# A relational graph layer with slice attention on one core: four steps of the per-tile pipeline at other places of its period

## The chip, the cores and the metric

One core of a Trainium2 chip runs the whole program. The time is the device time of one execution in microseconds (us); the figures are medians over runs. The engines are named as the profile names them: PE is TensorE (PEld its weight loads), DVE VectorE, ACT ScalarE, POOL GpSimd, SP SyncE. All data are float32.

## The reference

Two residual layers over x of 12500 nodes and 256 features, with 212500 edges sorted by target:

```python
edge_index = jnp.stack([src, dst])
x = x + gnn(layernorm(x), weight, sl_w, sl_b, edge_index, edge_type, 12500)
x = x + ffn(layernorm(x)[None], W_fx, ..., temperature)[0]

# gnn: a message for each edge by its type (8 types), mean over a node's edges
hW = jnp.einsum('nd,rde->rne', h, weight)
m = segment_sum(hW[edge_type, src], dst)
return h @ sl_w.T + sl_b + m / maximum(deg, 1)

# ffn: attention over 64 slices in each of 8 heads
slice_weights = softmax((x_mid @ W_slice + b_slice) / temp)      # x_mid = x @ W_x + b_x
slice_token = einsum('bhnc,bhng->bhgc', fx_mid, slice_weights) / (slice_norm + 1e-5)
out_slice = attention(slice_token @ W_q, slice_token @ W_k, slice_token @ W_v)
out_x = einsum('bhgc,bhng->bhnc', out_slice, slice_weights)
return out_x @ W_out + b_out
```

## The kernel before

The nodes are cut into 98 tiles of 128. The program has four stages: `prepare` (normalise x into a table in HBM, turn the edge lists into index and key columns), `main_pass`, `token_stage` (the small attention over slices) and `output_pass` (one product of the stored slice weights with the mixed tokens for each tile, and the residual).

`main_pass` is the stage that the change touches. It runs 98 periods, in 14 turns of 7 (`TPT`); turns 2 to 13 are a loop, so each engine jumps back once in 7 periods. A period handles 17 chunks (`CPT`) of 128 edges. For each chunk c:

- POOL gathers the 128 source rows of the table with an indirect DMA into `rows[:, c, :]` (L1114). It waits until the chunk at the same place of the period before has been multiplied (`summed`), so it may be up to 17 chunks ahead.
- PE multiplies these rows with a one-hot matrix `spot` (L1287, four matmuls in the profile), which gives the sums by edge type and target for 12 neighbouring nodes, in one of 3 PSUM banks (`BANKS`). Chunk 0 of a period waits for the add of chunk 15 of the period before, chunk 1 for that of chunk 16, the others for the add three or more back.
- DVE adds the result into the ring `acc` at an offset that it reads from a register (L1210). It also builds the one-hot matrices for the next period, in four batches behind chunks 4, 8, 12 and 16 (`BATCH`, L1190).

Beside the chunks run the steps of the tiles, in a software pipeline that is written out by hand. `beside(i, k)` gives for a period the tiles one to four places back, with an offset of -17, 0, 17 and 34, and a step with the number n of a tile is issued in the place c of the period in which offset + c = n. So S_XN = 22 means place 5 of the period in which the tile's offset is 17. Within a place, PE issues the chunk's matmuls first, then for each of the tiles, nearest first, its messages and steps. DVE issues the tiles' steps first, then the chunk's add, then the build; ACT has its steps alone. In words, a tile's steps are:

- S_HT, S_HTC, S_OWN, S_OWNADD: transpose the normalised row of the node, copy it (ACT), multiply it with the self-loop weights (L823, into `p_x`), add it to x (L699, DVE).
- messages (places 1, 4, 7 and 11, L1302): 32 matmuls a tile of `acc` with the relation weights, into `p_acc`.
- S_DEG, S_XS, S_STATS, S_AGGR, S_STD, S_XN: degree, new x (L714), its mean and variance (DVE), the deviation (ACT, L765 and L768), the normalised x in `xn` (L727, DVE).
- S_XT, S_XTC, S_LG, S_ADD, S_MIN, S_EXP: transpose xn (L830), copy (ACT), the slice logits (L842), bias (L736), minimum (L740), exponentials (ACT, L786).
- S_INV, S_SW, S_SUM: reciprocal, the slice weights `sw` (L755), their sum (L760), all DVE.
- S_TOK (L849, PE): products of `sw` with `xn` into the token sums. S_SWT (L864, PE): transposes of `sw`. S_SWTC (L794, ACT): their copy into `sx`. S_OUT is read nowhere.

SP stores `sx` to HBM (L691) as soon as the copy is made, and behind that loads x and table row of the next period's tile (L684, L685). ACT clears the part of `acc` that a tile has used (L1140) in place 16, behind its steps, and then makes an index list (L1133). `p_x` is one PSUM bank that the transposes and the own products share. The end of the pass, the last four tiles, is written out as a list of steps.

Of the kernel before, what the change touches and what calls it, by code (L numbers as in the profile page):

```python
# [23 lines left out]
CPT = -(-E // N)  # L24
# [49 lines left out]
def program(nc, x, src, dst, typ, w_rel, sl_w, sl_b, w_fx, b_fx, w_x, b_x, w_slice, b_slice,  # L74
# [7 lines left out]
    with ExitStack() as whole:  # L82
# [26 lines left out]
        with ExitStack() as graph:  # L109
            acc = sb(graph, "acc", [P, PLANES, RING + LOC])  # L110
            idx = sb(graph, "a_idx", [P, TPT, CPT], U32)
            srcs = sb(graph, "srcs", [P, CHUNKS])
            keys = sb(graph, "keys", [P, CHUNKS])
            w_sb = sb(graph, "w_sb", [P, DH, R, MW])
            start_row = sb(graph, "start_row", [1, CHUNKS], I32)
            flag = sb(graph, "flag", [1, 1], I32)
            bfull = sb(graph, "bfull", [P, HG])
            wxs = sb(graph, "wxs", [P, DH, HG])
            slT = sb(graph, "slT", [P, DH, D])
            with ExitStack() as scope:  # L120
                prepare(nc, scope, sb, ps, sem, passed, x, src, dst, typ, w_rel, sl_w, sl_b, w_x, b_x, w_slice,
                        b_slice, temp, table, starts, ident, ones, acc, idx, srcs, keys, w_sb, start_row, flag,
                        bfull, wxs, slT)
            release()
            with ExitStack() as scope:
                main_pass(nc, scope, sb, ps, sem, passed, x, dst, typ, table, sums, mid, ident, ones, acc, idx,
                          srcs, keys, w_sb, start_row, flag, bfull, wxs, slT, tok, tok_sum)
            release()
# [410 lines left out]
def main_pass(nc, scope, sb, ps, sem, passed, x, dst, typ, table, sums, mid, ident, ones, acc, idx,  # L539
# [105 lines left out]
    tok_ok = sem("s_tok_ok")  # L645


    S_HT, S_HTC, S_OWN, S_OWNADD = 10 - CPT, 11 - CPT, 13 - CPT, 14 - CPT
    S_DEG, S_XS, S_STATS, S_AGGR, S_STD, S_XN = 14, 15, 16, 17, 18, 22
    S_XT, S_XTC, S_LG, S_ADD, S_MIN, S_EXP = 23, 24, 26, 28, 29, 30  # L650
    S_INV, S_REAL, S_SW, S_SUM, S_TOK, S_SWT, S_SWTC, S_OUT = 35, 36, 37, 39, 43, 47, 48, 50
    STEPS = 3 * CPT
    MSG = (1, 4, 7, 11)

# [934 lines left out]
```

## Time and profile before

| | us |
|---|---|
| median of 3 runs | 2517.38 |
| lowest, highest | 2515.28, 2518.66 |
| the profiled execution | 2525.44 |
| its span | 2523.4 |

| engine | busy us | share of the span | instructions |
|---|---|---|---|
| PE | 2283.7 | 90% | 13306 |
| PEld | 1973.6 | 78% | 13306 |
| POOL | 1684.3 | 67% | 1797 |
| DVE | 1335.0 | 53% | 3689 |
| ACT | 696.4 | 28% | 2400 |

The mean granted clock of TensorE is 0.982 of full speed. The busy share is an average over stages; idle time of an engine is counted apart, with what ended it (the releaser, behind "<-"). "Issue" is a wait for nothing that the profile shows. POOL's busy time is that of its gather instructions; the time that it needs between two of them is in their idle time.

### The profile page before, as it was taken

To read this page: it belongs to the slowest core of one execution; us is meant where nothing else is said; L and a number is where in the kernel's file an instruction comes from. 1 tells how busy PE (TensorE), PEld (TensorE's weight loads), DVE (VectorE), ACT (ScalarE), POOL (GpSimd) and SP (SyncE) were. 2 spreads that over 40 slices of the span, in tenths; PEclk is the share of its full clock that TensorE was granted. 3 is DMA by queue.
4 is the path that set the end of the run, shared out by engine and by line. 5 is a ranking of instruction groups with operands and counts; after the bars stand their busy time and mean duration, and the time that the engine had idled before them with its cause. 6 is when DMAs were issued, how large, how long until landed. Compare 5 with 4: busy or idle time off the path is not lost. (4 is left out here: it accounts for less than half of the span.)

```text
span 2523.4 us, 50477 instructions
## 1 busy us (share of the span) xinstructions
PE 2283.7 (90%) x13306; PEld 1973.6 (78%) x13306; DVE 1335.0 (53%) x3689; ACT 696.4 (28%) x2400; POOL 1684.3 (67%) x1797
## 2 busy tenths in 40 slices
PE   1369999999999999999999999999999999998999
PEld 0258888888878888888788878888888888886888
DVE  5635555555555555555555556555555555552222
ACT  5602222223323323233233323333233233221000
POOL 0067777777777777777777777777777777750550
PEclk9999999999999999999999999999999999998899
DMA  8843444444444444444444444444444444443792
GB/s 255 256 120 114 126 133 136 134 135 137 136 136 135 131 132 136 138 136 137 135 137 135 136 138 136 137 137 135 126 135 137 137 137 136 136 107 131 279 375 76
DMA packets 169181, 372.18 MB, mean 147 GB/s; under 512 B 38098, under 2 KB 86363, under 8 KB 168861
## 3 DMA queue, kind: packets, MB, share of 16 engines
q0 software_dynamic: 79968, 218.47, 30.4%
q1 hardware_dynamic: 74781, 137.09, 16.0%
q10 hardware_dynamic: 14112, 12.85, 1.5%
q8 instruction: 140, 2.29, 0.4%
q14 instruction: 180, 1.47, 0.2%
HBM read 304.04 MB, written 64.23 MB: 146 GB/s over the span
## 5 line engine op out<-in xcount | busy, mean ns | idle before, releaser
L1114 POOL DMA_INDIRECT a_rows<-table,a_idx x1666 | 1609.1, 966 | 511.3 <-issue 366.3
L1287 PE MATMUL ap_chunk<-a_spot,a_rows 128*128 128x96 f32 x6664 | 928.4, 278 | 136.4 <-DVE acc L1210 66.6
L1287 PEld LDWEIGHTS ap_chunk<-a_spot,a_rows 128*128 128x128 f32 x6664 | 879.0, 195 | 210.4 <-DVE acc L1210 82.4
L1210 DVE TENSOR_TENSOR acc<-acc,ap_chunk 128x192 f32 x1666 | 586.5, 352 | 769.6 <-PE ap_chunk L1287 703.2
L1302 PE MATMUL ap_acc<-w_sb,acc 128*128 128x257 f32 x3136 | 777.0, 391 | 0.4 <-DVE s_sx L714 0.4
L1302 PEld LDWEIGHTS ap_acc<-w_sb,acc 128*128 128x128 f32 x3136 | 579.1, 195 | 71.0 <-issue 0.6
L786 ACT ACTIVATE s_ex<-s_lg,s_least 128x64 f32<-128x64 f32 x776 | 258.8, 335 | 155.7 <-DVE s_least L740 155.7
L777 ACT ACTIVATE s_hT<-sp_x 128x256 f32<-128x256 f32 x98 | 37.6, 384 | 712.9 <-PE sp_x L818 712.9
L1190 DVE TENSOR_TENSOR a_spot<-a_count,keys 128x384 f32<-128x384 f32 (+1 forms) x392 | 225.8, 577 | 1.1 <-issue 1.1
L849 PEld LDWEIGHTS sp_tok<-s_xn,s_sw 128*128 128x128 f32 x784 | 149.6, 191 | 64.3 <-issue 45.4
L849 PE MATMUL sp_tok<-s_xn,s_sw 128*128 128x256 f32 x784 | 187.0, 382 | 2.9 <-DVE s_sw L755 2.9
L842 PE MATMUL sp_lg<-wxs,s_xT 128*128 128x512 f32 x392 | 187.1, 600 | 0.0
L772 ACT ACTIVATE s_xT<-sp_x 128x256 f32<-128x256 f32 x98 | 37.7, 384 | 521.8 <-PE sp_x L830 517.3
L1140 ACT ACTIVATE acc<-acc 128x2048 f32<-128x2048 f32 x91 | 172.6, 1897 | 4.8 <-DVE s_deg L706 4.8
L1535 PE MATMUL op_o<-mix,o_sl 128*128 128x256 f32 x784 | 169.5, 379 | 0.3 <-PEq L1387 0.3
L1535 PEld LDWEIGHTS op_o<-mix,o_sl 128*128 128x128 f32 x784 | 148.9, 190 | 20.7 <-issue 0.5
L1524 POOL TENSOR_TENSOR o_sl<-o_sl,o_bo 128x256 f32<-128x256 f32 x98 | 70.0, 725 | 132.7 <-POOLq L1387 97.9
L786 ACT ACTIVATION_READ_ACCUMULATOR s_ex<-s_lg,s_least 128x1 f32 x776 | 144.9, 187 | 0.0
L1553 DVE TENSOR_TENSOR o_ot<-op_o,o_sl 128x256 f32<-128x256 f32 x98 | 41.6, 425 | 129.1 <-PE op_o L1535 125.2
L842 PEld LDWEIGHTS sp_lg<-wxs,s_xT 128*128 128x128 f32 x392 | 67.5, 192 | 47.1 <-issue 46.9
L823 PE MATMUL sp_x<-slT,s_hT 128*128 128x256 f32 x392 | 103.4, 386 | 0.0
L1093 POOL IOTA a_count<- 128x128 f32 x1 | 0.2, 237 | 125.0 <-POOLq L99 125.0
(167 smaller groups left out, 1272.0 us busy)
## 6 DMA issues: line engine op xcount, KB each, us to landing
mid<-s_sx SPq DMA_DIRECT2D x98, 384.0 KB, 2.9
o_sl<-mid SPq DMA_DIRECT2D x98, 384.0 KB, 14.2
a_rows<-table,a_idx POOLq DMA_INDIRECT x1666
p_x<-in_x SPq DMA_DIRECT2D x14, 896.0 KB
table<-p_hn SPq DMA_DIRECT2D x14, 896.0 KB, 8.5
s_bs<-in_x SPq DMA_DIRECT2D x98, 128.0 KB, 3.0
s_hrow<-table SPq DMA_DIRECT2D x98, 128.0 KB, 3.9
out<-o_ot ACTq DMA_DIRECT2D x98, 128.0 KB, 5.4
```

Source lines behind the costliest of these rows:

```text
L786: e = nc.scalar.activation(to_ex[:, h * G:(h + 1) * G], from_lg[:, h * G:(h + 1) * G], ACT.Exp, scale=-1.0, bias=from_least[:, h:h + 1], a ...
L823: e = nc.tensor.matmul(p_x[:, 0:D], hT[:, h, :], slT[:, h, :], start=(h == 0), stop=(h == DH - 1))
L842: e = nc.tensor.matmul(p_lg[:, :], xT[:, h, :], wxs[:, h, :], start=(h == 0), stop=(h == DH - 1))
L849: e = nc.tensor.matmul(p_tok[:, j, :], sw[:, j * P:(j + 1) * P], xn[:, k, :], start=(isinstance(t, int) and t == 0 and j % 2 == 0), stop=F ...
L1114: pool.indirect_dma_start(out=rows[:, c, :], out_offset=None, in_=table, in_offset=bass.IndirectOffsetOnAxis(ap=idx[:, k, c:c + 1], axis=0 ...
L1140: nc.scalar.activation(acc[:, :, slot(k)], acc[:, :, slot(k)], ACT.Copy, scale=0.0).then_inc(cleared, 1)
L1190: nc.vector.tensor_tensor(spot[:, c0:c1, :], count[:, 0:KEYS].rearrange("p (a n) -> p a n", a=1).to_broadcast((P, c1 - c0, KEYS)), keys[:, ...
L1210: nc.vector.tensor_tensor(a, a, p_chunk[:, c % BANKS, 0:KW].rearrange("p (a l) -> p a l", l=LOC), ALU.add).then_inc(added, 1)
L1287: e = nc.tensor.matmul(p_chunk[:, c % BANKS, h * KEYS:(h + 1) * KEYS], rows[:, c, h * P:(h + 1) * P], spot[:, c, :], start=True, stop=True)
L1302: e = nc.tensor.matmul(p_acc[:, 0:MW], acc[:, a, slot(k)], w_sb[:, a // R, a % R, 0:MW], start=(a == 0), stop=(a == PLANES - 1))
L1524: nc.gpsimd.tensor_tensor(x1, x1, bo[:, :], ALU.add).then_inc(xb_ok, 1)
L1535: m = nc.tensor.matmul(p_o[:, t % RING_O, 0:D], sl[:, k, j * P:(j + 1) * P], mix[:, j, :], start=(j == 0), stop=(j == 3))
```

## The change

Eight of the constants that say in which place a tile's step is issued change. Own products and own add go from 13 and 14 to 15 and 16 (of the period with offset -17); the normalising from 22 to 20; transposes and copy of xn from 23 and 24 to 24 and 25; the token products from 43 to 47; the transposes of the slice weights and their copy from 47 and 48 to 49 and 50. S_HT and S_HTC stay.

```diff
-    S_HT, S_HTC, S_OWN, S_OWNADD = 10 - CPT, 11 - CPT, 13 - CPT, 14 - CPT
-    S_DEG, S_XS, S_STATS, S_AGGR, S_STD, S_XN = 14, 15, 16, 17, 18, 22
-    S_XT, S_XTC, S_LG, S_ADD, S_MIN, S_EXP = 23, 24, 26, 28, 29, 30
-    S_INV, S_REAL, S_SW, S_SUM, S_TOK, S_SWT, S_SWTC, S_OUT = 35, 36, 37, 39, 43, 47, 48, 50
+    S_HT, S_HTC, S_OWN, S_OWNADD = 10 - CPT, 11 - CPT, 15 - CPT, 16 - CPT
+    S_DEG, S_XS, S_STATS, S_AGGR, S_STD, S_XN = 14, 15, 16, 17, 18, 20
+    S_XT, S_XTC, S_LG, S_ADD, S_MIN, S_EXP = 24, 25, 26, 28, 29, 30
+    S_INV, S_REAL, S_SW, S_SUM, S_TOK, S_SWT, S_SWTC, S_OUT = 35, 36, 37, 39, 47, 49, 50, 50
```

Every step stays in the same period of its tile, so the list of steps at the end is as it was, and no instruction is added or removed.

## Rows read from the trace of the kernel before

**Rows 1.** The page's groups: line, engine, tiles | busy us, mean ns | idle before

```profile
L1114 POOL DMA_INDIRECT a_rows<-table,a_idx x1666 | 1609.1, 966 | 511.3 <-issue 366.3
```

**Rows 2.** Waits: who waited for whom: us in total, times, longest

```profile
POOL a_rows L1114 <- issue: 366.3, 1190, 4.1
...
POOL a_rows L1114 <- PE ap_chunk L1287: 142.3, 467, 0.3
...
PE ap_chunk L1287 <- DVE acc L1210: 66.6, 92, 1.4
...
PE ap_chunk L1287 <- DMA a_rows<-table,a_idx: 37.7, 30, 21.5
```

**Rows 3.** Timeline of POOL, first and last gather: start us, us, what [idle before]

```profile
137.14 1.17 POOL L1114 DMA_INDIRECT a_rows<-table,a_idx  x1 [4.11 <-issue]
...
2252.51 0.95 POOL L1114 DMA_INDIRECT a_rows<-table,a_idx  x1 [0.30 <-issue]
```

**Rows 4.** Timeline of POOL, two long gathers

```profile
955.51 1.41 POOL L1114 DMA_INDIRECT a_rows<-table,a_idx  x1 [0.30 <-issue]
...
1061.41 1.28 POOL L1114 DMA_INDIRECT a_rows<-table,a_idx  x1 [0.30 <-PE ap_chunk L1287]
```

**Rows 5.** Timeline of DVE at the same two places

```profile
955.10 0.41 DVE L727 TENSOR_SCALAR s_xn<-s_sx,s_mv,s_dev 128x256 f32<-128x256 f32 x1
955.42 0.68 DVE L760 TENSOR_TENSOR s_sw_sum<-s_sw_sum,s_sw 128x512 f32<-128x512 f32 x1
...
1061.17 0.69 DVE L755 TENSOR_TENSOR s_sw<-s_ex,s_inv 128x512 f32<-128x512 f32 x1 [0.27 <-issue]
```

**Rows 6.** Timeline of POOL, one period, three of its gathers

```profile
1467.02 0.95 POOL L1114 DMA_INDIRECT a_rows<-table,a_idx  x1 [0.30 <-issue]
1468.27 0.99 POOL L1114 DMA_INDIRECT a_rows<-table,a_idx  x1 [0.30 <-issue]
...
1478.32 0.95 POOL L1114 DMA_INDIRECT a_rows<-table,a_idx  x1 [0.30 <-issue]
```

**Rows 7.** Timeline of DVE, the same period and the start of the next

```profile
1466.43 0.69 DVE L755 TENSOR_TENSOR s_sw<-s_ex,s_inv 128x512 f32<-128x512 f32 x1 [0.21 <-issue]
...
1467.79 0.65 DVE L1190 TENSOR_TENSOR a_spot<-a_count,keys 128x480 f32<-128x480 f32 x1
...
1468.68 0.68 DVE L760 TENSOR_TENSOR s_sw_sum<-s_sw_sum,s_sw 128x512 f32<-128x512 f32 x1
...
1479.72 0.55 DVE L1190 TENSOR_TENSOR a_spot<-a_count,keys 128x384 f32<-128x384 f32 x1
...
1484.05 0.55 DVE L1190 TENSOR_TENSOR a_spot<-a_count,keys 128x384 f32<-128x384 f32 x1
...
1487.80 0.69 DVE L755 TENSOR_TENSOR s_sw<-s_ex,s_inv 128x512 f32<-128x512 f32 x1 [0.20 <-issue]
```

**Rows 8.** Timeline of PE, the same period

```profile
1474.12 1.89 PE L849 MATMUL sp_tok<-s_xn,s_sw 128*128 128x256 f32 x8
...
1479.53 1.05 PE L823 MATMUL sp_x<-slT,s_hT 128*128 128x256 f32 x4
1480.42 0.60 PE L864 MATMUL sp_lg<-ident,s_sw 128*128 128x128 f32 x4
...
1483.36 0.69 PE L1287 MATMUL ap_chunk<-a_spot,a_rows 128*128 128x96 f32 x4 [1.02 <-DVE acc L1210]
1484.28 0.66 PE L1287 MATMUL ap_chunk<-a_spot,a_rows 128*128 128x96 f32 x4 [0.24 <-DVE acc L1210]
```

**Rows 9.** Timeline of ACT, the same period

```profile
1464.29 0.20 ACT L768 ACTIVATE s_dev<-s_dev 128x1 f32<-128x1 f32 x1
```

**Rows 10.** The chain that ended last, by time

```profile
2351.26 169.47 PE op_o L1535 x784
```

**Rows 11.** Windows: us, busy us of each engine, granted clock, DMA share, GB/s

```profile
137.00:2253.00 2116.00, 1997.10 (x11976) 1735.03 (x11977) 1186.41 (x3209) 598.79 (x2163) 1608.64 (x1666) 0.99 0.46 134
...
1055.00:1060.00 5.00, 4.72 (x19) 3.64 (x19) 1.01 (x4) 0.50 (x2) 3.78 (x4) 0.67 0.63 188
```

## The prediction, written before the changed kernel was run

> **What bounds the kernel now.** I read the page's table of groups first, then the chain, the waits, and at last the timeline engine by engine. The chain of waits covers only the last stage: 169.5 us of output products [rows 10]. It says nothing of the 2116 us in which the edges are gathered, so the bound of that stage has to be found otherwise. PE is busy 90% of the span, which invites the guess that it is PE. The rows of GpSimd say something else. Its 1666 indirect gathers have a mean of 966 ns and an idle time of 511.3 us around them [rows 1], and that idle time is nearly all in pieces of 0.30 us: 366.3 us over 1190 of them put down to issue, and 142.3 us over 467 put down to PE, none of the latter longer than 0.3 us [rows 2]. A gather that had to wait for a buffer would show more than 0.3 us, so these are the queue's own gaps. From its first gather at 137.14 to the end of its last at 2252.51 + 0.95 = 2253.46 [rows 3] GpSimd issues without a stop. That stretch is a sum: 1666 x (0.946 + 0.305) = 2084 us for a gather of the usual length (0.95 in the rows, 946 ns unrounded) and its gap, and (966 - 946) ns x 1666 = 33 us by which some gathers are longer; 2084 + 33 = 2117, against 2116.3 measured. **GpSimd's issue is the bound of the main pass; PE follows it a few us behind, with 1997 of these 2116 us busy, 20.4 a period and 1.2 idle [rows 11].** PE's own waits are for the vector engine's adds (66.6 us over 92) and, rarely, for a gather (37.7 us over 30, of which one is 21.5) [rows 2].
>
> **Where the 33 us come from.** A gather of 1.41 us begins at 955.51; the vector engine's sum of slice weights (L760) began at 955.42 and ends at 956.10. Another of 1.28 us begins at 1061.41, with the slice weights' product (L755) running from 1061.17 to 1061.86 [rows 4, 5]. In both the gather ends 0.82 us after that vector instruction (956.92, 1062.69). So a gather that begins while such an instruction runs is held, and lasts 0.82 us plus what was left of it, if that is above 0.946. The instructions that hold have both tensor operands in SBUF: L755, L760, the one-hot builds of L1190 (0.55 or 0.65 us), and weakly the normalising L727. The adds of L1210, which read PSUM, run beside hundreds of gathers of 0.95 us. The cost is then all in the phase: an instruction that begins 0.04 us or more ahead of a gather costs it up to 0.55 us; one that begins just behind it costs nothing.
>
> The SBUF page of the Trainium skill (SBUF — State Buffer, "Who interferes with whom") names the shared port pair of VectorE and GpSimd, and infers that a tensor_tensor does not stall descriptor generation. In these rows it does hold the gather. By that page's inference the placing of L755 and L760 could not move the time at all, which is one way to the second rival below.
>
> **The change, part by part.** No instruction is added or removed, on any engine or queue. Places are counted as chunks of a period; the last period that I use as a pattern is the one in rows 6 to 8, where PE has nearly caught up with the gathers.
>
> *Own products 13 to 15, own add 14 to 16, transposes of the weights 47 to 49 (13 to 15), token products 43 to 47 (9 to 13).* On PE the own products take 1.05 us, the transposes 0.60 and the token products 1.89 a period; the next product starts 0.16 before the end of one (1480.42 against 1479.53 + 1.05), so they hold PE for 0.89, 0.44 and 1.73 us [rows 8]. Chunks 10 to 13 come 1.73 us sooner, 14 and 15 by 0.89 + 0.44 = 1.33 us, chunk 16 stays. What PE waits for now is chunk 0 of a period, 1.02 us [rows 8]: it needs the add of chunk 15, which stands behind own add, degree, and x1 on the vector engine. With chunks 14 and 15 sooner, and the own add behind add 15 instead of ahead of add 14, add 15 ends before PE is at chunk 0, and this wait of 0.8 to 1.0 us goes. On the sum this is **nothing**: PE then comes sooner to gathers that aren't there yet. The wait is hidden by GpSimd's issue; it would be worth its 67 us only if PE were the bound. Queued behind the own add are now statistics, add 16 and a build; chunk 1 needs add 16, and I put a remainder of 0 to 0.3 us on it, also hidden. The copy of the weights out of PSUM and SP's store of slices behind it come about 0.9 us later on their queues, and the loads of the next tile behind the store; each of these is used a period or more later. ScalarE's clearing of acc and its index list stand behind this copy, so the deviation can start up to 1.5 us later; it ends at 1464.29 + 0.20 now, while L727 at its new place comes where L755 stands now, at 1466.43, so it still isn't waited for [rows 9, 7].
>
> *Transposes of xn 23 to 24.* 0.22 us of PE move past chunk 7's messages. Logits at 26 wait for their copy, 1.8 us behind: no cost.
>
> *Normalising 22 to 20.* L727 leaves its place between the build behind chunk 4 and L760, and stands ahead of L755 behind chunk 2. L760 comes 0.32 us sooner, L755 that much later [rows 5].
>
> So the sum is the change in what is held. PE will be caught up in most periods, since without the wait at chunk 0 it gains about 1 us more on GpSimd in each, whose shortest period is 17 x 1.251 = 21.27 us. Only after a loop jump (each 7 periods; there PE's granted clock over 5 us is 0.67, a mix of 2.4 and 1.2 GHz [rows 11]) does it fall behind, for about two periods by my estimate. In a caught-up period the phases stand still, set by the landing of a gather, instead of sweeping over all values. Shifting the pattern period:
>
> - Build behind chunk 12: now 1479.72 to 1480.27. 1.7 us sooner it is 1478.02 to 1478.57, and a gather begins at 1478.32 [rows 7, 6]: 0.25 + 0.82 - 0.946 = 0.12; with landings 0.2 us later 0.32. I take **0.16**.
> - L755: now 1487.80 [rows 7]. The wait at chunk 0 and its remainder (1.02 + 0.24, some 1.3 with the slower first products) go, L727 comes ahead: -1.3 + 0.32, so 1486.8 to 1487.5. A gather begins at 1478.32 + 7 x 1.251 = 1487.08, later by what was held before it: 0 to 0.3, I take **0.08**.
> - Build behind chunk 4: L755 is out of its way, so it begins at 1467.1 instead of 1467.79, and a gather begins at 1467.02. It just misses; landing 0.1 us sooner it holds for 0.5. I take **0.12** (one in four).
> - L760: 1468.68 - 0.32 - 0.7 = 1467.7 to 1468.35, the gather at 1468.27: nothing; with landings 0.2 later 0.15. **0.07**.
> - Build behind 16: 1484.05 less the 1.3 us of waits, 1482.8 to 1483.3, between the gathers at 1478.32 + 3 and + 4 x 1.251 (1482.07, 1483.32): **0**. The build behind 8 is not moved and held nothing: **0**.
>
> That is 0.43 us a period. For the two of seven that sweep, a random phase gives (L - 0.16)²/(2 x 1.251) for an instruction of L us: 0.11 + 0.11 + 0.10 + 3 x 0.06 = 0.50. The mean is (5 x 0.43 + 2 x 0.50)/7 = 0.45, times 98 periods 44 us, against 33 now: **+11 us**. The tail is the same to 0.5 us: its first message product waits 0.4 us for L714 now, which comes sooner.
>
> The profiled execution took 2525.4 us (span 2523.4), 8 above the median of the runs. 2525.4 + 11 = 2536.5, as a median 2517.4 + 11 = **2528.5 us, 0.45% slower**.
>
> **The rivals.**
>
> *The phases fall clear (not slower; chance 0.27).* The same mechanism: if gathers land 0.2 to 0.3 us later or sooner than in the pattern, all six instructions fit between gathers. For it: in the pattern period only one gather is held, by 0.04 us (0.99 at 1468.27 [rows 6]), the store that disturbs landings moves, and the longest run of holding instructions, L1190 with L727 and L760, is broken up. It decides where the five caught-up periods cost under 0.3 us. At 0.12 a period the total is 5 x 14 x 0.12 + 2 x 14 x 0.50 = 22 us: -11, 2506 us; with the swept ones lower too, 2504.
>
> *No difference (0.20).* More of one and less of the other cancel within 5 us, or the placing does not matter at all, in spite of rows 4 and 5: 2517.
>
> *PE is the bound after all (0.05).* Then the waits for adds come back: -67 us, 2451. Against it are the 0.3 us gaps, 1657 times.
>
> *PE loses its clock (0.04).* Its 1.2 us of idle time a period then stand together ahead of one or two chunks. Each fall as at the loop jump costs 5 x (1 - 0.67) = 1.65 us [rows 11], against 1.2 to spare, so it decides only if it comes in nearly every period: up to 98 x 0.45 = +44 us, +10 to +44.
>
> My forecast has **0.44**. Its own range is +5 to +36 us (0.8 us in each caught-up period is 5 x 14 x 0.8 + 14 = 70 us). The range to hold 8 in 10 is 2504 to 2553. What a measurement of this kernel tells from no change is about 0.2%, 5 us. Faster: 0.27 + 0.05 = 0.32; same 0.20; slower 0.44 + 0.04 = 0.48.
>
> **What would show it.** The gathers' gaps must stay 0.30 us; their mean times 1666 less 1576 us is the held time, and its change must be the change of the time. PE's wait for adds at chunk 0 must be gone, and waits for gathers of about 1 us a period stand in its place. The builds behind chunk 12 and 4 should be the ones that hold. I am wrong if gathers show gaps above 0.3 us, if the held time moves and the time doesn't, or if the held time falls.

## The result: 2542.1 us, 1.04% slower, and the profile after

| | before | after |
|---|---|---|
| median, us | 2517.45 | 2542.12 |
| lowest, highest | 2515.28, 2518.66 | 2538.24, 2555.33 |
| the profiled execution | 2525.44 | 2538.24 |
| its span | 2523.4 | 2536.2 |
| granted clock, mean | 0.982 | 0.989 |

The ratio is 1.0104, 95% interval 1.0083 to 1.0126: +24.7 us where +11 was forecast. The sign was right, and the time is inside the range of 2504 to 2553 and the forecast's own of +5 to +36, but over half of the increase had not been forecast.

The span line and the page's groups of the kernel after (columns as in [rows 1]):

```profile
span 2536.2 us, 50477 instructions
...
L1114 POOL DMA_INDIRECT a_rows<-table,a_idx x1666 | 1628.5, 977 | 510.9 <-issue 351.9
...
L1287 PE MATMUL ap_chunk<-a_spot,a_rows 128*128 128x96 f32 x6664 | 925.1, 278 | 164.2 <-DMA a_rows<-table,a_idx 110.1
```

Against [rows 1] the gathers' idle time is the same to 0.4 us, and their busy time is 19.4 us more: the queue still never waits, and some gathers last longer. The waits of the kernel after, against [rows 2]:

```profile
POOL a_rows L1114 <- issue: 351.9, 1144, 3.7
...
POOL a_rows L1114 <- PE ap_chunk L1287: 149.6, 491, 0.3
...
PE ap_chunk L1287 <- DMA a_rows<-table,a_idx: 110.1, 101, 22.9
```

PE now waits for gathers, 101 times instead of 30. Its wait for adds, 66.6 us before, is 32.1 us over 85. First and last gather, against [rows 3], and the chain, against [rows 10]:

```profile
137.51 1.17 POOL L1114 DMA_INDIRECT a_rows<-table,a_idx  x1 [3.73 <-issue]
...
2272.30 0.95 POOL L1114 DMA_INDIRECT a_rows<-table,a_idx  x1 [0.30 <-issue]
```

```profile
2364.04 169.47 PE op_o L1535 x784
```

From the first gather to the end of the last are 2273.25 - 137.51 = 2135.7 us, against 2116.3: +19.4, exactly what the gathers are longer. The output products take 169.47 us in both. Between the last gather and the first output product lie 97.8 us before and 90.8 after, and the windows of the last 52 us of this show the granted clock that went with it (columns as in [rows 11]). Before:

```profile
2247.00:2299.00 52.00, 44.01 (x208) 34.71 (x206) 20.76 (x52) 16.67 (x80) 4.94 (x6) 0.97 0.20 47
2299.00:2351.00 52.00, 48.70 (x254) 35.86 (x254) 14.52 (x20) 1.05 (x2) 0.00 (x0) 0.67 0.41 138
```

After:

```profile
2312.00:2364.00 52.00, 45.76 (x278) 33.94 (x278) 17.57 (x26) 3.78 (x15) 0.00 (x0) 0.84 0.43 151
```

Granted clock 0.67 against 0.84, both mixes of 1.2 and 2.4 GHz; in the 52 us ahead of it, before, TensorE had 0.97 with 44.0 us busy. A second profile of the kernel before (below) has 0.84 in this stretch, again behind 0.97, and 90.2 us. So this is not the change's doing, since the kernel before has been seen in both: the first profile of before was 7 us unlucky there, which is most of the 8 us by which it stood above the median. The span grew by 12.8 us: +19.4 held, -7.0 behind the gathers, +0.4 for a later first gather.

**Who holds the gathers.** A gather counts as held by a vector instruction if it lasts over 0.96 us and ends within 16 ns of 0.818 us behind that instruction's end. By that rule all but 0.5 us of the 33.1 us before and of the 52.5 after have an owner; what the table leaves out is 0.7 us or less each, of L727 and of another sum in `acc`:

| held us (by place) | before | after | change | forecast for after |
|---|---|---|---|---|
| L755, slice weights | 5.5 | 18.0 | +12.5 | 8 |
| L760, their sum | 10.0 | 9.6 | -0.4 | 7 |
| build behind chunk 4 | 3.9 | 5.7 | +1.8 | 12 |
| build behind chunk 8 | 5.3 | 6.5 | +1.2 | 0 |
| build behind chunk 12 | 4.2 | 7.9 | +3.7 | 16 |
| build behind chunk 16 | 3.6 | 4.0 | +0.4 | 0 |

(Forecast: cost in a caught-up period times 98.) Two thirds of the increase are L755's. In the kernel after, POOL and then DVE, where L727 now stands directly ahead of L755:

```profile
1409.13 1.43 POOL L1114 DMA_INDIRECT a_rows<-table,a_idx  x1 [0.30 <-issue]
1410.86 0.94 POOL L1114 DMA_INDIRECT a_rows<-table,a_idx  x1 [0.30 <-issue]
```

```profile
1408.20 0.35 DVE L1210 TENSOR_TENSOR acc<-acc,ap_chunk 128x192 f32 x1 [1.22 <-PE ap_chunk L1287]
1408.73 0.41 DVE L727 TENSOR_SCALAR s_xn<-s_sx,s_mv,s_dev 128x256 f32<-128x256 f32 x1 [0.17 <-issue]
1409.06 0.68 DVE L755 TENSOR_TENSOR s_sw<-s_ex,s_inv 128x512 f32<-128x512 f32 x1
1409.66 0.35 DVE L1210 TENSOR_TENSOR acc<-acc,ap_chunk 128x192 f32 x1
```

L755 ends at 1409.74, the gather at 1410.56, 0.82 later, and has lost 0.48 us: L755 started 0.07 us ahead of it. More often the lead is 0.27 us, and the gather loses 0.28. In the same kernel, POOL and DVE:

```profile
363.53 1.22 POOL L1114 DMA_INDIRECT a_rows<-table,a_idx  x1 [0.30 <-PE ap_chunk L1287]
```

```profile
362.89 0.46 DVE L727 TENSOR_SCALAR s_xn<-s_sx,s_mv,s_dev 128x256 f32<-128x256 f32 x1
363.27 0.67 DVE L755 TENSOR_TENSOR s_sw<-s_ex,s_inv 128x512 f32<-128x512 f32 x1
```

### The profile page after: what moved, and what is told of

The parts are those of the page before. It is cut to its first block and busy times, and to the rows that moved or that the text cites. A ratio compares the mean times of both kernels' runs of the same rounds, so it can differ in the third digit from the quotient of the medians.

```text
span 2536.2 us, 50477 instructions
## 1 busy us (share of the span) xinstructions
PE 2268.6 (89%) x13306; PEld 1959.6 (77%) x13306; DVE 1344.5 (53%) x3689; ACT 699.7 (28%) x2400; POOL 1703.9 (67%) x1797
## 3 DMA queue, kind: packets, MB, share of 16 engines
q1 hardware_dynamic: 74781, 137.09, 15.7%
## 5 line engine op out<-in xcount | busy, mean ns | idle before, releaser
L1114 POOL DMA_INDIRECT a_rows<-table,a_idx x1666 | 1628.5, 977 | 510.9 <-issue 351.9
L1210 DVE TENSOR_TENSOR acc<-acc,ap_chunk 128x192 f32 x1666 | 587.4, 353 | 782.3 <-PE ap_chunk L1287 714.4
L849 PEld LDWEIGHTS sp_tok<-s_xn,s_sw 128*128 128x128 f32 x784 | 142.6, 192 | 19.3 <-DVE s_sw L755 3.3
L777 ACT ACTIVATE s_hT<-sp_x 128x256 f32<-128x256 f32 x98 | 37.7, 384 | 336.0 <-PE sp_x L818 336.0
L794 ACT ACTIVATE s_sx<-sp_lg 128x512 f32<-128x512 f32 x94 | 56.1, 597 | 214.9 <-PE sp_lg L864 214.9
## 6 DMA issues: line engine op xcount, KB each, us to landing
o_sl<-mid SPq DMA_DIRECT2D x98, 384.0 KB, 14.3
```

Source lines behind the costliest of these rows:

```text
L849: e = nc.tensor.matmul(p_tok[:, j, :], sw[:, j * P:(j + 1) * P], xn[:, k, :], start=(isinstance(t, int) and t == 0 and j % 2 == 0), stop=F ...
L1114: pool.indirect_dma_start(out=rows[:, c, :], out_offset=None, in_=table, in_offset=bass.IndirectOffsetOnAxis(ap=idx[:, k, c:c + 1], axis=0 ...
L1210: nc.vector.tensor_tensor(a, a, p_chunk[:, c % BANKS, 0:KW].rearrange("p (a l) -> p a l", l=LOC), ALU.add).then_inc(added, 1)
```

## The experiments

My theory was that the time is what vector instructions with two SBUF operands hold, by their phase to the gathers, and that L755, put 0.32 us later by L727, has most of it. Its rivals: that PE's new order (caught up, waiting for gathers) is what costs; and that the builds are the ones, as I had forecast. All ratios are against runs of the kernel before on the same chip (medians from 2517.1 to 2521.5 us). In this table "stretch" is from the first gather to the end of the last, "gaps" what the gathers waited beyond 0.31 us, summed; each stretch is 2083.3 us plus held plus gaps, within 0.2 us where there are no gaps and within 0.7 elsewhere. Since "held" is the gathers' duration beyond 0.946 us each, this sum only says that the queue's own gap is 0.305 us in every kernel; who holds is read from the ends of the gathers, gather by gather, and tested by the experiments.

| kernel | median us | ratio (95%) | stretch | held | by L755 | gaps | builds held |
|---|---|---|---|---|---|---|---|
| before | 2517.45 | 1 | 2116.3 | 33.1 | 5.5 | 0 | 16.9 |
| before2 | 2518.82, one run | | 2115.9 | 32.5 | 4.4 | 0 | 15.6 |
| after | 2542.12 | 1.0104 (1.0083 to 1.0126) | 2135.7 | 52.5 | 18.0 | 0 | 24.1 |
| again | 2548.44 | 1.0128 (1.0111 to 1.0145) | 2135.0 | 51.8 | 21.5 | 0 | 23.5 |
| xn_only | 2541.81 | 1.0096 (1.0080 to 1.0111) | 2136.4 | 53.1 | 25.9 | 0 | 21.0 |
| all_but_xn | 2532.24 | 1.0053 (1.0033 to 1.0072) | 2129.3 | 45.9 | 9.0 | 0 | 22.7 |
| after_xn21 | 2533.14 | 1.0056 (1.0040 to 1.0072) | 2128.2 | 44.7 | 8.9 | 0 | 23.9 |
| nudge | 2529.78 | 1.0037 (1.0024 to 1.0049) | 2125.6 | 42.4 | 18.9 | 0 | 22.8 |
| nudge2 | 2549.66 | 1.0113 (1.0091 to 1.0134) | 2138.1 | 36.4 | 11.1 | 18.2 | 13.5 |
| delay | 2531.97 | 1.0048 (1.0029 to 1.0067) | 2129.3 | 45.9 | 4.3 | 0 | 17.8 |
| delay2 | 2573.32 | 1.0210 (1.0187 to 1.0234) | 2162.5 | 59.5 | 14.3 | 19.5 | 11.8 |
| cut_sw | 2560.96 | 1.0156 (1.0123 to 1.0189) | 2147.3 | 47.6 | 3.8 | 16.1 | 36.8 |
| split_before | 2614.10 | 1.0378 (1.0363 to 1.0392) | 2201.7 | 21.2 | 3.3 | 96.5 | 7.4 |
| split_after | 2503.65 | 0.9946 (0.9929 to 0.9964) | 2099.0 | 15.7 | 3.4 | 0 | 6.9 |
| act_sw_before | 2538.27 | 1.0068 (1.0045 to 1.0092) | 2123.4 | 18.3 | | 21.6 | 7.0 |
| act_sw_after | 2499.28 | 0.9926 (0.9900 to 0.9952) | 2094.1 | 10.8 | | 0 | 6.3 |
| spread | 2492.84 | 0.9885 (0.9865 to 0.9906) | 2091.7 | 8.4 | | 0 | 5.6 |

**again**: the changed kernel once more, unedited.

> The changed kernel once more, for a second trace and a narrower interval. Theory H (the time is GpSimd's 1666 gathers at 1.251 us plus the time for which vector instructions with two SBUF operands hold some of them): the second trace has another held time, since the phases differ from run to run, and its gather stretch is 2084 us + held to 1 us. Held 45 to 70 us, time 2535 to 2550. Rival P (the gathers are not what ends last; PE, which now waits for landings and loses clock, sets the time): gather stretch and held time do not move together, or gaps over 0.3 us appear between gathers.

Held 51.8 us, stretch 2135.0: the decomposition repeats to 0.7 us. L755's part varies between executions of one program, 18.0 and 21.5 us, with the sum (L760) at 9.6 and 6.7 against it.

**before2**: the kernel before once more, unedited.

> The kernel before once more, for a second trace. Theory H: its held time is lower than 33 us if the profile's first execution was an unlucky one (8 us above the timed median), and the gather stretch is 2084 us + held again: 2105 to 2118 us.

The stretch is the same (2115.9), and held is 32.5, so the first profile's bad luck was not in the holds, as I had thought possible. What was 7 us longer in the first profile is the 97.8 us behind the gathers, 90.2 here. (xn_only, below, has the granted clock of 0.67 there too, and 97.2 us.)

**xn_only**: of the change, the normalising and its transposes alone.

```diff
-    S_DEG, S_XS, S_STATS, S_AGGR, S_STD, S_XN = 14, 15, 16, 17, 18, 22
-    S_XT, S_XTC, S_LG, S_ADD, S_MIN, S_EXP = 23, 24, 26, 28, 29, 30
+    S_DEG, S_XS, S_STATS, S_AGGR, S_STD, S_XN = 14, 15, 16, 17, 18, 20
+    S_XT, S_XTC, S_LG, S_ADD, S_MIN, S_EXP = 24, 25, 26, 28, 29, 30
```

> The kernel before with one part of the change: normalising 22 to 20, transposes and copy of xn one later. PE still waits for the add of chunk 15, so the phases still sweep. Theory H with the order on the vector engine as the cause (L727 ahead of L755 puts L755 on the gathers): L755's held time rises from 5.5 to 12 us or more, the time by 7 to 15 us. Rival H2 (the cause is PE being caught up, through the own and token products' places): the held time stays within 6 us of 33 and the time of 2517.

It costs 24.7 us, as the whole change did in its first runs (it had 31.3 in those of again), and more than I expected; held rises to 53.1, of it 25.9 by L755. Its waits:

```profile
PE ap_chunk L1287 <- DVE acc L1210: 69.7, 97, 1.3
PE ap_chunk L1287 <- DMA a_rows<-table,a_idx: 40.9, 47, 22.9
```

These are those of the kernel before (66.6 and 37.7 us [rows 2]). PE still has its stall at chunk 0, and the loss is all there: PE's new order isn't needed for it. Whether that order costs too, the next run asks.

**all_but_xn** is the other half, own products, token products and transposes of the weights at their new places:

```diff
-    S_HT, S_HTC, S_OWN, S_OWNADD = 10 - CPT, 11 - CPT, 13 - CPT, 14 - CPT
+    S_HT, S_HTC, S_OWN, S_OWNADD = 10 - CPT, 11 - CPT, 15 - CPT, 16 - CPT
-    S_INV, S_REAL, S_SW, S_SUM, S_TOK, S_SWT, S_SWTC, S_OUT = 35, 36, 37, 39, 43, 47, 48, 50
+    S_INV, S_REAL, S_SW, S_SUM, S_TOK, S_SWT, S_SWTC, S_OUT = 35, 36, 37, 39, 47, 49, 50, 50
```

> The change without its normalising part: own, token products and transposes of the weights at their new places, normalising at 22 and transposes of xn at 23 and 24 as before. Theory H: PE's wait for adds at chunk 0 goes (from 61 us to under 20) and waits for gathers take its place, at no gain; the held time of L755 is not the 18 to 26 us of the kernels with the normalising at 20 but under 12; 2505 to 2530 us. Rival P (PE caught up is itself what costs): 2535 or more.

```profile
PE ap_chunk L1287 <- DMA a_rows<-table,a_idx: 106.7, 116, 22.9
...
PE ap_chunk L1287 <- DVE acc L1210: 28.7, 84, 1.5
```

The stall at chunk 0 goes, PE waits for gathers 116 times, and the time rises by 0.5%. L755 is at 9.0 us as expected (under 12), but the builds go from 16.9 to 22.7 and the sum from 10.0 to 14.3. So both rivals are partly right: PE's new order, without L727's move, costs 10.7 us, by the same holds and with no gaps, and of 12.8 us more held L755 has only 3.5. The time came out 2 us above the range I gave. The halves don't add up: +20.0 and +12.8 us of held time, +19.4 together.

**after_xn21**: the changed kernel with L727 one place later (`S_XN` 21 instead of 20), so that it stands behind L755 again and not ahead of it.

> The changed kernel with the normalising at 21 instead of 20, so L755 comes ahead of L727 and the add of chunk 3 lies between them. Theory H: L755 comes 0.32 us sooner against the gathers and its held time falls from 20 to 10 us or less; 2520 to 2535 us unless the build behind chunk 4, which comes later, takes it back. Rival P: 2542 as the changed kernel.

L755 falls from 18.0 to 8.9 us, and the ratio from 1.0104 and 1.0128 to 1.0056: one instruction of 0.41 us, one place over, is worth 0.5 to 0.7%. The lead of L755's start ahead of the next gather shows how. In the kernel after it is between 0.205 and 0.285 us in 43 of 94 periods (the value 0.27 over and over), in before in 2 of 94, in xn_only in 27, in all_but_xn in 6, in after_xn21 in 2. So the phase did stand still in many periods, but at a lead of 0.27, which costs 0.68 - 0.27 - 0.13 = 0.28 us each time; these 43 hold 12.7 of L755's 18.0 us. In after_xn21 it stands still as well, in 47 of 94 periods between 0.50 and 0.69 us, longer by about what L727 took ahead of it, and there L755 holds next to nothing. POOL and DVE of after_xn21:

```profile
364.44 0.95 POOL L1114 DMA_INDIRECT a_rows<-table,a_idx  x1 [0.30 <-PE ap_chunk L1287]
```

```profile
363.82 0.69 DVE L755 TENSOR_TENSOR s_sw<-s_ex,s_inv 128x512 f32<-128x512 f32 x1
```

**nudge** and **nudge2** put a plain delay ahead of L755 in the kernel before, by an instruction that holds nothing (all 77 instances of L740, a reduce, that run as a gather begins, in the traces of before and after, leave it at 0.95 us). It is a minimum over 4 or 8 heads of the exponentials into a buffer that nothing reads, with everything else where it was:

```diff
+            if not general:
+                nc.vector.tensor_reduce(idle[:, 0:4], heads(softmax_in(t, general)[2])[:, 0:4, :], AX_X, ALU.min)
             nc.vector.tensor_tensor(heads(sw[:, :]), heads(softmax_in(t, general)[2]), per_head(inv[:, 0, :]), ALU.mult)
```

> The kernel before with an added vector instruction ahead of L755 that by the traces never holds a gather: a minimum over 4 heads of the exponentials (128 x 256, some 0.4 us, the form of L740, which ran at the start of 77 gathers of 0.95 us), written to a tile of its own. Unlike the memset it moves L755 and adds no hold. Theory H: shifting L755's recorded starts by 0.43 us gives it a held time of 13 to 14 us against 5; it measures 11 to 18, all held together 38 to 46, the time 2523 to 2532. If the memset alone made the earlier kernel slow: held 33 and 2517.

> The same with all 8 heads (128 x 512, 0.68 us), so L755 comes 0.7 us later. Theory H with phases alone: L755's held time 8 to 10 us, less than with the half, and the time 2518 to 2528. Theory C (a longer chain on the vector engine makes PE wait for L727 and gathers then wait for PE): gaps above 0.31 us of 5 us or more, and slower than with the half.

One period of nudge on DVE:

```profile
1410.25 0.36 DVE L1213 TENSOR_TENSOR acc<-acc,ap_chunk 128x192 f32 x1 [1.24 <-PE ap_chunk L1290]
1410.80 0.42 DVE L757 TENSOR_REDUCE x_idle<-s_ex 128x4 f32<-128x256 f32 x1 [0.20 <-issue]
1411.13 0.68 DVE L758 TENSOR_TENSOR s_sw<-s_ex,s_inv 128x512 f32<-128x512 f32 x1
```

The product starts 0.33 us behind the start of the reduce, as it did behind L727 (1409.06 - 1408.73), so the delay is the size of the change's. L755 goes from 5.5 to 18.9 us held, as in the changed kernel (I had expected 18 at most). **That the delay alone raises L755's share is shown**; the time rises by 9.3 us, for 9.3 us more held: L755 +13.4, the builds +5.9, and the sum, from 10.0 to 0.7, -9.3. So the others' phases move with the delay too, and this run doesn't isolate L755 in the time. What the numbers follow is L755's own curve: I took the 98 recorded starts of L755 of the trace before, moved all by s against the gathers, and summed what they would hold. For s of 0, 100, 200, 320, 450, 600 and 750 ns that is 5.6, 8.7, 12.2, 16.1, 12.9, 11.2 and 9.6 us (the second trace gives 17.2 at 320). The lowest value of the curve over all shifts is 3.3 us, the highest 16.5. Before stood near its minimum, and the change moved it to the top. nudge, moved by 0.34, measured 18.9; nudge2, moved by 0.60, measured 11.1 against 11.2. But in nudge2 the time rose by 1.1%, since the delay came through elsewhere:

```profile
POOL a_rows L1117 <- PE ap_chunk L1290: 171.4, 505, 2.1
...
PE sp_x L833 <- DVE s_xn L728: 32.9, 77, 5.1
```

The gathers' wait for PE is up to 2.1 us now, no longer the queue's own 0.3: PE waits for L727 at its transposes in place 6, its chunks come late, and 18.2 us of gaps open. So the vector engine's slack there is between 0.34 and 0.60 us, and the held time is the whole cost only while gaps stay at 0.30.

**delay** and **delay2** were my first way to do this, with a memset in place of the reduce.

```diff
+            if not general:
+                nc.vector.memset(idle[:, :], 0.0)
```

(128x400 in delay, 128x850 in delay2.)

> The kernel before with all places as they were, and one added vector instruction, a memset of 128 x 400 to a tile of its own, right ahead of L755 (about 0.4 us, next to what L727 puts there in the change). Theory H with L755's phase as the cause: L755's held time rises from 5.5 to 15 us or more though no step of the pipeline is moved, and the time by 12 to 30 us. Rival H3 (the cause is that L727 left its place between the build and L760, which sets the phases of those two): the held time of L755 stays under 10 us and the time within 6 us of 2517.

> As the kernel with the added memset ahead of L755, but 128 x 850 instead of 128 x 400, so L755 comes some 0.9 us later than in the kernel before instead of 0.43. Theory H (only the phase against the gathers counts): shifting L755's 98 recorded starts in the trace of before by 0.45 gives a held time of 13 to 14 us, by 0.9 about 10 us, so a longer delay is the cheaper one: L755's held time 8 to 13 us, against 17.7 at the shorter delay, and the time no longer than with the shorter delay (2520 to 2534). Rival D (a delay costs by its length, on the vector engine's chain): more than with the short one, 2540 or above.

Both missed, because the memset holds gathers too, and what follows it directly prolongs that. In delay 23.7 us are held to the end of L755, but 19.4 of them by gathers that began in the memset or up to 0.03 us ahead of it, so before L755 or at most 0.02 us behind its start; L755's own are 4.3 us, no more than before, and the time, +10.4 us, is below the +12 to +30 expected. In delay2, POOL, then DVE:

```profile
254.33 1.91 POOL L1117 DMA_INDIRECT a_rows<-table,a_idx  x1 [0.30 <-PE ap_chunk L1290]
```

```profile
254.11 0.77 DVE L757 MEMSET x_idle<- 128x850 f32 x1 [0.34 <-issue]
254.79 0.63 DVE L758 TENSOR_TENSOR s_sw<-s_ex,s_inv 128x512 f32<-128x512 f32 x1
```

The gather begins with the memset running, and ends at 256.24, which is 0.82 behind the end of the product, not of the memset (254.88). Of the 59.5 us held 31.6 are of such chains, in 37 gathers, and L755's own 14.3. So neither run says anything of L755's curve; nudge and nudge2 do.

**split_before, split_after**: the holding instructions cut into short ones, in either kernel. Builds one chunk at a time, L755 and L760 in four quarters, one behind the other.

```diff
-                    nc.vector.tensor_tensor(spot[:, c0:c1, :], ..., ALU.is_equal).then_inc(built, 1)
+                    for b0 in range(c0, c1):
+                        e = nc.vector.tensor_tensor(spot[:, b0:b0 + 1, :], ..., ALU.is_equal)
+                    e.then_inc(built, 1)
-            nc.vector.tensor_tensor(sw_sum[:, :], sw_sum[:, :], sw[:, :], ALU.add).then_inc(sum_ok, 1)
+            for a in range(4):
+                e = nc.vector.tensor_tensor(sw_sum[:, slot(a)], sw_sum[:, slot(a)], sw[:, slot(a)], ALU.add)
+            e.then_inc(sum_ok, 1)
```

> The kernel before, with each holding instruction cut into short ones: the one-hot builds one chunk at a time (0.25 us instead of 0.55 or 0.65), slice weights and their sum in four quarters (0.28 instead of 0.69). Same results, 19 more vector instructions a period. Theory H: by (L - 0.16)^2 / (2 x 1.251) a period holds 17 x 0.003 + 8 x 0.006 + 0.025 = 0.12 us, 12 us in all instead of 33, so 2517 - 21 = 2496 us. Rival P: the vector engine gets 3 us a period busier and gathers are not the bound: 2517 or slower.

> The changed kernel, with the same cut of the holding instructions. Theory H: held falls from 53 to 12 us as well, the places of the steps no longer matter, and the time comes to that of the cut kernel before within 5 us: 2493 to 2501. Rival P: what the places cost is PE's or the landings', so it stays some 20 us behind the cut kernel before.

In the changed kernel held falls from 52.5 to 15.7 us, and the time by 45 us against that of again on the same chip, to 0.54% below the kernel before; 2493 to 2501 had been expected. Most of the held time hangs on the length that an instruction has, then. In the kernel before the same cut takes held to 21.2 us, but the time went up by 3.8% where 2496 was expected:

```profile
POOL a_rows L1121 <- PE ap_chunk L1296: 238.5, 523, 3.8
...
PE sp_x L837 <- DVE s_xn L727: 38.4, 77, 4.9
```

The cut costs the vector engine 2.8 us of busy time a period (13.3 to 16.2), and L727, in place 5 behind the builds, then comes late for the transposes in place 6; PE waits, and the gathers with it, up to 3.8 us. With L727 in place 3 and the transposes in place 7 (the change) the same cut leaves no gap at all. **This is probably what the change is good for**: L727 has four places until it is needed instead of one. It is worth nothing as long as the vector engine has room; between the two split kernels lie 110 us. (That it is L727's place is argued from the wait named, 38.4 us over 77, and not shown: the own products were moved too, and I did not try them apart.)

**cut_sw**: the kernel before with L755 and L760 in quarters, the builds whole.

> The kernel before with only the slice weights and their sum cut into quarters, the builds whole: 6 more vector instructions a period instead of 19. Theory H: the 15 us held by L755 and L760 fall to 3 to 5, and no gather waits for PE: 2502 to 2512 us. Rival D (any more instructions on the vector engine cost here, as in the kernel with all of them cut): 2540 or more.

A miss. L755 falls to 3.8 and L760 to 3.6 us, but the longer DVE chain (14.2 us a period) moves the builds, which now hold 36.8 us instead of 16.9, and opens 16.1 us of gaps. Taking one instruction's cost away by a cut puts all behind it at another phase.

**act_sw_before, act_sw_after**: as the split ones, and the slice weights made by ScalarE, as eight products of one head each, in the place of L755. The DVE half of it:

```diff
-        if n == S_SW:
+        if n == S_SW and (general or ends(t, general)):
```

and ScalarE's:

```diff
+        if n == S_SW:
+            ...
+            for h in range(H):
+                e = nc.scalar.activation(sw[:, h * G:(h + 1) * G], ex[:, h * G:(h + 1) * G], ACT.Copy, scale=inv[:, 0, h:h + 1])
+            e.then_inc(sw_ok, 1)
```

> The same on the kernel before: builds and sum cut, slice weights on ScalarE, normalising at 22. The cut kernel before had gathers waiting for PE, which waited for L727. With 1.1 us less on the vector engine ahead of it: theory H says that gaps above 0.31 us fall from 96 us to under 30 and the time to 2495 to 2525; if the chain from L1210 to L727 stays late, 2560 or more.

> The changed kernel with builds and sum cut as before and the slice weights made by ScalarE, one activation with a scale for each head, in place 37: the vector engine has 1.1 us less a period than in the cut kernel and L755 holds nothing. Theory H: held 15.7 less 3.1 and the unattributed part, 10 to 13 us: 2496 to 2502 us. Rival: ScalarE's 8 instructions delay its copies, PE waits for them and gathers get gaps: above 2503.

In the changed kernel held falls to 10.8 us and the time to 2499.3. In the kernel before, at as much vector work (15.1 us a period), gaps of 21.6 us remain, under the 30 expected, but the time is above the 2495 to 2525 that were expected.

**spread**: act_sw_after with the pieces not in a row but one to a chunk: a build of one chunk behind each chunk's add (below), for which PE waits chunk by chunk, and the four quarters of the sum in the places of S_SUM to S_SUM + 3.

```diff
-                            for n, (c0, c1) in enumerate(BATCH):
-                                if ahead and c == c1 - 1:
-                                    build(i + (k + 1) // TPT, (k + 1) % TPT, n)
+                            if ahead:
+                                build(i + (k + 1) // TPT, (k + 1) % TPT, c)
```

> From the kernel with the slice weights on ScalarE and the changed places: the one-hot builds not in four bursts but one behind each chunk's add, and the four quarters of the sum in four places (39 to 42), so that no two holding instructions run back to back. In the cut kernels gathers were held to the end of such a row of pieces. Theory H: held 5 to 9 us instead of 10.8 and 2490 to 2499 us. Rival: the add behind each build comes 0.1 us later 17 times and PE, which has 3 banks, waits: 2500 or more.

```profile
L1133 POOL DMA_INDIRECT a_rows<-table,a_idx x1666 | 1584.5, 951 | 511.1 <-issue 351.5
```

2492.84 us (2491.61 to 2494.83), 1.15% under the kernel before and 1.9% under the changed one; held is 8.4 us. The stretch is 2091.7, of which 2083.3 are the gathers' own issue, so this source is used up but for 8 us. It is the fastest kernel of the study.

## Why the prediction was right in its direction and wrong in its size

- **The bound.** Right. GpSimd's issue bounds both kernels, and gaps stay at 0.30 us. In all 17 traces the queue's own gap is 0.305 us, and the stretch grows by what is held and by gaps beyond 0.31.
- **The hold rule.** Right. In after 9.6 + 18.0 + 24.1 of 52.5 us end 0.82 us behind L760, L755 and the builds. The Trainium skill (SBUF — State Buffer, "Who interferes with whom") infers that a tensor_tensor does not stall descriptor generation. For the gathers of this kernel the runs contradict it: taking L755 off the vector engine and shortening the others leads from 52.5 us held to 10.8, and by that page's inference the change should have come out at 2517. Each of these gathers also reads a column of indices from SBUF; no run has a DMA of GpSimd that reads none, so for those nothing is shown.
- **PE's stall at chunk 0 goes and is worth nothing.** Right. It went with all_but_xn (28.7 us of waits for adds), stayed with xn_only (69.7), and the latter is the one that costs more. PE's waits for gathers did grow, by 72 us in all, 0.7 a period, where I said 1.
- **The phase stands still in caught-up periods.** Right for L755, but in fewer periods than the five of seven in the sum: lead 0.27 us in 43 of 94. In before the phase did not sweep over all values either (see below).
- **L755, 0.08 us a period.** This is the step that failed. I had it start at 1486.8 to 1487.5 about a gather at 1487.08, so the lead that came, 0.27, is at the early end of my own span; I took a value out of the middle. Measured: 18.0 and 21.5 us in two traces, 0.18 and 0.22 a period, against 8 us in the sum. With L755 at its measured 18.0 the sum would have been some +21.
- **The other terms** were missed singly and cancelled, which is luck: builds behind 12 and 4 with 7.9 and 5.7 us instead of 16 and 12; L760 9.6 instead of 7; builds behind 8 and 16, costed at nothing in a caught-up period, 6.5 and 4.0. "The builds behind chunk 12 and 4 should be the ones that hold" was wrong: all four hold, 4.0 to 7.9 us each, and L755 alone holds 18.0.
- **Why.** I worked from one period, while the trace holds 98 of them. In before the lead of L755 differs by the period's place in the turn of 7 (0.68, 1.12, 0.41 and 0.60 us recur). Moving all 98 recorded starts by 0.32 us, a sum that needs the trace of before alone, gives 16 to 17 us for L755, +11 to +13 over before, and shows that before was near its minimum, so that nearly every shift of L755 loses.
- **From the profile to the median.** I took the difference of the profiles for that of the medians. In the stretch of the gathers it is +19.4 (+18.7 in the second trace of after against the first of before), while the medians rose by 24.7 and, in the second set of runs, 31.3. Both profiled executions of the changed kernel (2538.24, 2541.91) lie below its medians (2542.12, 2548.44). That leaves 5 and 13 us. Of the 13 a trace shows 4: behind the gathers again has 94.2 us, where before2 has 90.2. The rest is in no trace that I have, and what it is stays open. In the executions that took longer the mean granted clock was lower: 0.987 at 2541.91 us and 0.979 at 2552.22 for the changed kernel, 0.993 at 2513.33 and 0.982 at 2521.68 for before. Which is cause there and which effect, no run tells.

Open too is why L755's lead settles so closely at 0.27. In after_xn21, where only L727's place differs, it settles at 0.50 to 0.69. That the next gathers' landings, which set when PE and so L755 start, are themselves put off by the hold would make a loop that draws the lead to one value, but I have argued this and not tested it.

## What to carry to other kernels

Where one engine's issue bounds a stage, read the mean duration of its instruction times their count less the undisturbed duration: it is a budget of what other engines take from it, and it can be followed to its owners instruction by instruction. To price a move by phase, shift all recorded instances, not one period, and ask first whether the present place is a minimum. Better than tuning the phase is to take it out of play: short holding instructions set apart from each other, or another engine for them, and for this the step that others wait for (here L727) needs its slack first.

## What the runs showed of the hardware that I had not expected

- **memset holds a gather**, with a single output operand and no input: a gather that begins in it ends 0.82 us behind the product that follows it directly, 31.6 us in delay2. What it holds without a product behind it, no run shows. Five gathers that had begun up to 0.13 us ahead of a memset were held as well; of those that had begun 0.09 us or more ahead all but one were not. Behind the reduce of nudge and nudge2 the same product prolongs only gathers that it was itself 0.03 us or more ahead of; the others that began in the reduce took 0.95 us. In before and after together, L740 (a reduce, 77 gathers) and the statistics L718 (70) ran as gathers began and left each at 0.95 us, and so did 376 adds L1210 that, if the 0.82 us held for them, would have made their gathers longer.
- **Instructions back to back count as one.** In split_after, POOL and DVE:

```profile
277.27 1.42 POOL L1121 DMA_INDIRECT a_rows<-table,a_idx  x1 [0.30 <-issue]
```

```profile
276.98 0.89 DVE L766 TENSOR_TENSOR s_sw_sum<-s_sw_sum,s_sw 128x128 f32<-128x128 f32 x4
```

The gather ends at 278.69, 0.82 behind the last of the four (277.87), though it began in the second and two boundaries lay between. Cutting helps only as the gather gets in between, and spread, with the pieces apart, holds 8.4 us against 10.8. L727, a tensor_scalar, is let go at its own end even where L760 starts before that.
- **The start decides.** An instruction that starts at least 0.04 us ahead of a gather holds it, one at the same time (0.02 us or less ahead) or behind does not, whatever its length, unless it follows another that holds directly. (The memset is the exception above.) Between 0.02 and 0.04 us both occur.
